# One recurrence step per group behind the next group's scores, and DVE's second copy of turned weights ahead of the step before it

**Profile.** One profiled execution on the slowest core, in us unless ns is written; L12 is line 12 of the kernel. 1 busy time (PEld: TensorE's weight loads), 2 busy tenths in 40 slices (PEclk: granted clock), 3 DMA queues, 4 the chain that ended last, 5 costly groups with the idle time before them and its releaser, 6 DMA issues.

```text
span 1494.3 us, 36099 instructions
## 1 busy us (share of the span) xinstructions
PE 1342.6 (90%) x13436; PEld 998.5 (67%) x13436; DVE 1043.2 (70%) x2335; ACT 1033.7 (69%) x3188; POOL 203.5 (14%) x313
## 2 busy tenths in 40 slices
PE   8999899988998889999888999998899999888755
PEld 6788666656676556777666667776676777666644
DVE  4776747766787878677787877878787777787300
ACT  4566677757777777777777777777877777777322
POOL 2000111110002320000232000023200000520000
PEclk9999999999999999999999999999999999999755
DMA  9222210004221212112011211201121121110100
GB/s 300 78 96 99 83 79 2 1 1 140 60 86 30 58 58 86 37 56 81 30 58 58 60 56 58 86 30 49 56 70 58 39 77 58 30 59 2 43 0 14
DMA packets 69885, 90.44 MB, mean 61 GB/s; under 512 B 5520, under 2 KB 58896, under 8 KB 69328
## 3 DMA queue, kind: packets, MB, share of 16 engines
q1 hardware_dynamic: 69600, 87.87, 18.3%
q0 software_dynamic: 112, 0.26, 0.1%
HBM read 71.33 MB, written 16.78 MB: 59 GB/s over the span
## 4 chain that ended last, share of the span: by engine, by line
PE 59%; DVE 18%; ACT 12%; issue 11%; POOL 1%; DMA 0%; ACTq 0%; DVEq 0%; SPq 0%; POOLq 0%
PE ps L1366 12%; PE ps L1740 11%; PE ps L1380 8%; PE ps L1373 7%; PE ps L1769 6%; DVE arena L1315 6%; ACT arena L829 4%; PE ps L1814 3%; PE ps L1443 2%; PE ps L1567 2%; PE ps L1584 2%; DVE arena L988 2%; ACT R L889 2%; DVE nmax L1295 1%; DVE nmax L1298 1%
## 5 line engine op out<-in xcount | busy, mean ns | idle before, releaser
L1366 PE MATMUL ps<-W,arena 128*128 128x128 f32 x2896 | 427.0, 282 | 11.3 <-ACT arena L829 8.3
L829 ACT ACTIVATE arena<-ps,nmax 128x512 f32<-128x512 f32 x640 | 434.6, 686 | 3.5 <-DVE nmax L1295 3.3
L1366 PEld LDWEIGHTS ps<-W,arena 128*128 128x128 f32 x2896 | 318.8, 144 | 160.5 <-issue 129.6
L836 ACT COPY arena<-ps 128x512 f32<-128x512 f32 x320 | 187.2, 585 | 217.7 <-PE ps L1366 211.9
L1295 DVE TENSOR_REDUCE nmax<-ps 128x1 f32<-128x512 f32 x320 | 206.0, 686 | 105.4 <-PE ps L1740 74.5
L1315 DVE COPY arena<-ps 128x512 f32<-128x512 f32 x320 | 213.6, 687 | 25.5 <-issue 10.8
L1740 PE MATMUL ps<-W,arena 32*128 32x512 f32 x1280 | 183.4, 640 | 37.4 <-DVE arena L1315 35.8
L1769 PE MATMUL ps<-arena 128*32 128x128 f32 x5120 | 173.8, 277 | 24.8 <-ACT arena L836 24.5
L1298 DVE TENSOR_REDUCE nmax<-ps 128x2 f32<-128x1024 f32 x160 | 193.8, 1211 | 0.0
L1769 PEld LDWEIGHTS ps<-arena 128*32 128x32 f32 x5120 | 130.6, 110 | 61.4 <-ACT arena L836 49.6
L442 POOL TENSOR_TENSOR st<-st,W 128x1 f32<-128x1 f32 x80 | 44.2, 553 | 907.5 <-DVE st L919 898.3
(11 more groups left out here) (249 smaller groups left out, 1748.6 us busy)
## 6 DMA issues: line engine op xcount, KB each, us to landing
W<-keys SPq DMA_DIRECT2D x48, 512.0 KB, 3.7
arena<-values SPq DMA_DIRECT2D x48, 512.0 KB, 5.0
keys<-W SPq DMA_DIRECT2D x16, 448.0 KB, 3.0
values<-W SPq DMA_DIRECT2D x16, 448.0 KB, 3.6
W<-keys SPq DMA_DIRECT2D x16, 256.0 KB, 2.8
arena<-values SPq DMA_DIRECT2D x16, 256.0 KB, 3.3
W<-in_pack SPq DMA_DIRECT2D x1, 3180.0 KB, 10.4
CX<-in_ctx SPq DMA_DIRECT2D x4, 512.0 KB, 11.4
```

Of the source, the lines that this page charges most:

```text
L829: nc.scalar.activation(Pr[:, a, :], ps[:, a, :], ACT.Exp, bias=nmax[:, u % 32:u % 32 + 1], accum_out=den[:, u % 32:u % 32 + 1]).then_inc(s ...
L836: nc.scalar.copy(PT[:, (4 * Q + a) % 8, :, :].rearrange("p k n -> p (k n)"), psT).then_inc(sem("u_ev_act"), 1)
L1366: ins = nc.tensor.transpose(dst[:, k * P:(k + 1) * P], src[:, k * P:(k + 1) * P], ident)
```

**Timings so far.**

| | before |
|---|---|
| time, median of 3 | 1494.03 us |
| profiled execution, span | 1494.3 us |
| PE busy (matmuls) | 1342.6 us, 90% |
| DVE busy | 1043.2 us, 70% |
| ACT busy | 1033.7 us, 69% |
| chain that ended last | PE 59%, DVE 18%, ACT 12%, issue 11% |

**Computes.**

```python
# each attention layer (8 or 16 heads, 16 or 32 wide):
scores = einsum('bhqd,bhkd->bhqk', q, k) * scale
p      = softmax(scores, axis=-1)
ctx    = einsum('bhqk,bhkd->bhqd', p, v)
x      = x + ctx @ Wo            # then norms, and a small MLP or a gelu
# behind the last layer, state s of 64 numbers for each of 4 batches:
s = silu(s @ A + u[:, t, :])     # t = 0 ... 511, one after the other
y[:, t, :] = s @ C
```

**Modification.** In the order of each engine's list and in nothing else:

- PE: the product of slot 4Q-1 stood ahead of the scores of quad Q; it now stands behind them, ahead of the turn of tile 3 of quad Q-1.
- DVE: the second copy of turned weights (tile 1) stood behind the operation of slot 4Q+2; it now stands ahead of it. The operation of slot 4Q-1 stood ahead of the maxima; it now stands between the first and the second maximum. The operation of slot 4Q stays behind the second.
- ACT: the tanh of slot 4Q-1 stood ahead of the pieces of `chains.at(2 * Q)`; it now stands behind them.

```diff
 # ACT
                 if Q:
                     keep_turned(Q - 1, 2)
+                chains.at(2 * Q)
                 scan(4 * Q - 1)
-                chains.at(2 * Q)
                 if Q:
                     keep_turned(Q - 1, 3)
                 scan(4 * Q)
 # DVE
             def maxima(Q, a):
-                u = 4 * Q + 2 * a
+                u = 4 * Q + a
                 dve.wait_ge(sem("u_s"), Q + 1)
-                if a == 0:
-                    for g in range(2):
-                        nc.vector.tensor_reduce(nmax[:, (u + g) % 32:(u + g) % 32 + 1], ps[:, g, :], AX, ALU.max,
-                                                negate=True).then_inc(sem("u_mx"), 1)
+                if a < 2:
+                    nc.vector.tensor_reduce(nmax[:, u % 32:u % 32 + 1], ps[:, a, :], AX, ALU.max,
+                                            negate=True).then_inc(sem("u_mx"), 1)
                     return
                 nc.vector.tensor_reduce(nmax[:, u % 32:u % 32 + 2], ps[:, 2:4, :], AX, ALU.max,
                                         negate=True).then_inc(sem("u_mx"), 1)
...
             for Q in range(NQ + 1):
                 chains.at(2 * Q)
+                if Q < NQ:
+                    maxima(Q, 0)
                 scan(4 * Q - 1)
                 if Q < NQ:
-                    maxima(Q, 0)
+                    maxima(Q, 1)
                 scan(4 * Q)
                 if Q < NQ:
-                    maxima(Q, 1)
+                    maxima(Q, 2)
...
                 chains.at(2 * Q + 1)
                 if Q < NQ:
                     keep_turned(Q, 0)
+                    keep_turned(Q, 1)
                 scan(4 * Q + 2)
-                if Q < NQ:
-                    keep_turned(Q, 1)
             scan(4 * NQ + 3)
 # PE
                 if Q < NQ:
                     scores(Q)
                 if Q == 0:
                     last_turn()
                     last_out()
+                scan(4 * Q - 1)
                 if Q:
                     turn_weights(Q - 1, 3)
                 scan(4 * Q)
...
                 if Q < NQ:
                     turn_weights(Q, 2)
-                scan(4 * Q + 3)
+            scan(4 * NQ + 3)
```

**After the run.** New time over old: 1.0208, so slower.

The kernel after takes 1525.40 us in the median (1521.59 to 1529.92, 4 runs) against 1493.95 us (4 runs of before): ratio 1.0208, interval 1.0187 to 1.0228, so 31 us slower. The profiled executions of the two, from which their rows come, span 1494.3 and 1520.0 us, 26 us apart; that of the kernel after is the shortest of its four.

The account below looks back on a forecast made before the run. It took ACT and DVE to set the pace, DVE's second copy gating the scores in some 70% of quads. Half of 48 us lost, plus 24, less 10 gained, made plus 13 or 14 us: 1507 us, range 1481 to 1528.

Parts of the forecast that it names:

- a wait ahead of the next product: PE ahead of slot 4Q's product: step takes 1.14 us, loads and a turn fill about 0.9, so PE stands some 0.2 us.
- the moved product costs 0.30 us in front of the turn: PE between scores and turn of tile 3: slot 4Q-1's product, free before, now puts its 0.30 us weight loads on the path.
- The sum of both: Moved product's loads and PE's wait for the next product together: 0.5 us in 97 quads, 48 us.
- half of it is hidden by ACT's copy and the exponentials: Of the 48 us, half reaches the end, plus 24 us; ACT's copy or the exponentials hide the rest.
- The gain from the early copy: DVE's 0.15 us operation no longer precedes the second copy; scores start earlier in some 70% of 97 quads: 10 us.
- The way to the other side: Turn of tile 3 and stall hide behind ACT and DVE; all 97 quads gain 0.15 us or more: 1479 us; faster 0.30.

**Why the prediction was right in its direction and too small in its size.**

**The main cause.** A quad (four heads) has four slots for steps of the recurrence, 4Q to 4Q+3. In the kernel before, the product of slot 4Q-1 stood ahead of the scores of quad Q, in time that PE waited anyway, and the 1.14 us in which PE makes the scores hid that step's trip over ACT (tanh) and DVE. The change put the product behind the scores, and this costs twice. The product pushes back the turn of the last weight tile and all that waits for it: in the 12 quads in which no step follows in slot 4Q, the time from the scores to the values product grew from 2.43 to 2.66 us. And only that turn (0.66 us) now stands between it and the next step's product, which needs its result. PE's loads stand idle ahead of the product of slot 4Q for 29.4 us (84 times) where it was 2.2 us (3 times), and chain pieces and values product queue behind: in the 84 quads with both steps the same time grew from 2.86 to 3.38 us. That is 0.22 us for the place and 0.30 us more for the wait, or 21 and 25 us of the 47 us that the stretch lost. With the next product moved behind the chain pieces, and its tanh and DVE operation later too, the wait fell to 5.2 us and the time from 1525.40 to 1505.45 us, against some 1494 us before: 20 of the 31 us. The Trainium skill ("TensorE: Matmul & The Clock Gate", Step-by-step: what each phase is for) says that only weight loads may be pulled ahead on PE and matmuls stay in program order. The trace agrees: in one quad of the kernel after, the chain matmuls begin at 824.24, right behind the product at 824.00 that had waited, and none passes it.

**That the kernel gets slower, by a wait ahead of the next product: right.** The wait was forecast at 0.2 us in each quad. It cost 0.30 us, and on the side of the loads the trace after has 0.35 us (29.4 us over 84). The estimate put the trip of a step of the kernel before against the loads and the turn; that DVE's operation comes up behind the first maximum (0.69 us) it named but gave no price. With the operation ahead of that maximum the wait was 0.23 us each time (19.4 us), and the time 1521.22 us, which is not clear of the kernel after, as the runs overlap.

**That the moved product costs 0.30 us in front of the turn: right in kind, a little too high.** It cost 0.22 us. In the trace after the turn's loads start 0.14 us behind the product's, and its matmuls 0.25 us behind the product's matmuls.

**The sum of both, 0.5 us in 97 quads or 48 us: right, in part by luck.** The stretch from scores to values product grew by 47 us. The one term was too high by 0.08 us, the other too low by 0.10 us; and both meet in 84 quads only, while 12 have the 0.22 us alone (the schedule has 96 steps in such a slot, not 97).

**That half of it is hidden by ACT's copy and the exponentials: wrong, and this is the step that failed.** The 47 us all reached the end: the 120 quads grew by 31 us, which is the 47 us less the 16 us won elsewhere. ACT's copy and the exponentials could hide nothing, as they were delayed too. Counted from the start of the scores, in the mean of the 120 quads, ACT's last copy starts at 1.82 us before and 2.02 us after, the first exponential at 2.43 and 2.67 us, the values product at 2.83 and 3.22 us. The exponentials also hold up the next scores more often, 59 times for 41. A delay can hide only behind an engine that is not delayed with it. Had the 48 us been left whole, less the 10 us of gain, the forecast would have been 1532 us; with the half it was 1507 us, and the 1525.40 us lay within the range of 1481 to 1528.

**The gain from the early copy, 10 us: right in its order.** From the values product to the next scores 0.13 us a quad were won, 16 us. Putting the copy back alone gave 1532.12 us, so the copy's own place is worth about 7 us; the rest of the 16 us comes with the other moves. That it is above all the product out of the way of the scores is likely, but was not split further.

**The way to the other side, 1479 us with the turn and the wait hidden behind ACT and DVE: did not come.** Nor is either of the two named parts a gain by itself. PE's part alone, on the kernel before, took 1544.89 us (51 us more): ACT then waits for the late product with its chain pieces behind it, and DVE for the tanh with its maxima behind it (166.0 us of DVE's idle time end with the tanh, against 62.9 us before). The copy alone took 1505.56 us (12 us more), as the scores still wait for the DVE operation behind the copy, through the product that stands in front of them. The two together, with the split maxima and the late tanh, cost 31 us and not 63: the early copy pays once the product is out of its way, and the late tanh repairs part of what the product's new place does. Putting the tanh back alone gave 1537.40 us, 12 us of such repair.

Of the last 11 us (1505.45 against 1494 us) the traces show where they stand: between scores and values 16.5 us are still lost, and behind them only 6 of the 16 us are won, while PE's loads now wait 24.4 us (48 times) ahead of slot 4Q+1. Open stays what the later tanh and DVE operation of slot 4Q do by themselves, so the 20 us are not a clean price of the wait.

**What to carry to other kernels.**

A serial chain woven into another pipeline pays for its trip over the engines unless long work of the first engine lies between two of its steps; before a step is moved, put the trip's length (here some 0.9 to 1.1 us from one product's loads to the next's) against the work that will lie on either side, the next step's side too. When two engines' orders are tied by one chain, a move on one of them may not pay alone (neither did here): follow what the moved instruction's successors on all engines wait for. And count a delay as hidden only where a row shows an engine that gates the end and does not wait for the delayed instruction.

**What the runs showed of the hardware that was not expected.**

A wait of PE of 0.35 us in 84 quads does not show in PE's busy share, 90% in the kernel before and 90% in the one after. The records of the products grew instead, from 92.0 to 108.5 us. The wait showed in the idle time ahead of two lines of ACT, which went opposite ways: ahead of the tanh it grew from 12.4 to 97.9 us, ahead of ACT's copy it shrank from 217.7 to 137.9 us.

A product of 4 columns on 128 x 128 float32 weights, with loads of 0.30 us, held up the next loads by 0.14 us only, as these began before the product's had ended (starts at 822.89 and 823.03). The next matmuls began 0.25 us behind the product's (822.89 and 823.14), and the quad lost 0.22 us by it.
